# Feed-forward scores: two examples at a time in two row tiles, the causal mask by TensorE

### What does this kernel compute?

```python
qk = x @ Wqk + bqk
q, k = (qk[..., :Cx], qk[..., Cx:])
q = q.reshape(Bx, Tx, E, HD)
k = k.reshape(Bx, Tx, E, HD)
for e in range(E):                      # E = 3
    qe = q[:, :, e]
    ke = k[:, :, e]
    if e == 0:
        ...                             # qe = a convolution of three taps over the tokens
    att = jnp.einsum('btd,bsd->bts', qe, ke) * scale
    mask = jnp.arange(S)[None, :] > rows
    att = _masked_softmax(att, mask[None])
    ys.append(jnp.einsum('bts,bsd->btd', att, ve))
```

### What was edited?

The scores of an even example and the odd one after it are computed together, in even steps, in the step's second part (behind the transposes of z, ahead of the value products). Each of the two banks gets the mask by a product of a bf16 identity with the bf16 mask, and then three products of 64 rows: the bank of row tile 0 (rows 0 to 63) has expert 0 of both examples and expert 2 of the even one, that of row tile 1 (rows 64 to 127) has expert 1 of both and expert 2 of the odd one. ScalarE copies no mask any more; it writes expert 2's queries and keys with four activations of 64 partitions x 250, in the place of one of 128 x 500 and one of 64 x 500. In even steps it does the values and the turned probabilities ahead of the exponentials. VectorE takes both banks' maxima in even steps.

```diff
@@ -1226,15 +1226,15 @@
-    k2 = [sb(f"f_k2{i}", [128, G, S]) for i in range(2)]
+    k2 = [sb(f"f_k2{i}", [128, G // 2, S]) for i in range(2)]
-    qk2 = [sb(f"f_qk2{i}", [128, G, S]) for i in range(2)]
+    q2 = [sb(f"f_q2{i}", [128, G // 2, S]) for i in range(2)]
@@ -1310,28 +1310,31 @@
                     last = nc.tensor.transpose(B_ZT[:, n * S:(n + 1) * S], z[(j - ZT) % 2][:, n * 64:n * 64 + 128],
                                                ident[0:S, 0:S])
                 last.then_inc(p["zT"], 1)
+        def step1(t, j, i):
             b = t - SC
-            if there(b, BATCH):
+            if (j - SC) % 2 == 0 and there(b, BATCH):
                 u, s = (j - SC) % 8 // 4, (j - SC) % 4
-                first = isinstance(b, int) and b < 2
                 if opening(b):
                     pe.wait_ge(att_d["cbd"], BATCH)
                     pe.wait_ge(att_d["off"], NG)
                 if s == 0:
                     pe.wait_ge(a["tile"], 3 * groups(i, j, SC) + 3)
                     pe.wait_ge(d["conv"], 3 * groups(i, j, SC) + 3)
-                if first:
-                    if b == 1:
-                        pe.wait_ge(att_d["rn"], BATCH // 2)
-                    nc.tensor.matmul(B_S[b][0:S, 0:NE * S], identb[0:S, 0:S], causalb[:, :, :].rearrange("p e s -> p (e s)"),
+                if opening(b):
+                    pe.wait_ge(att_d["rn"], BATCH // 2)
+                else:
+                    pe.wait_ge(a["exp"], b)
+                for x in B_S:
+                    nc.tensor.matmul(x[0:S, 0:NE * S], identb[0:S, 0:S], causalb[:, :, :].rearrange("p e s -> p (e s)"),
                                      start=True, stop=False, skip_group_check=True)
-                else:
-                    pe.wait_ge(a["mask"], b - 1)
-                for e, (ql, kr) in enumerate([(q0c[u], k01[u]), (q1[u], k01[u]), (qk2[u], k2[u])]):
-                    last = nc.tensor.matmul(B_S[(j - SC) % 2][0:S, e * S:(e + 1) * S], ql[:, s, :], kr[:, s, :], start=False, stop=(e == NE - 1),
-                                            skip_group_check=True)
+
+                for n, x, operands in ((0, s, ((q0c, k01), (q1, k01))), (1, s + 1, ((q0c, k01), (q1, k01))),
+                                       (2, s // 2, ((q2, k2), (q2, k2)))):
+                    for w, (q, k) in enumerate(operands):
+                        rows = slice(HD * w, HD * (w + 1))
+                        last = nc.tensor.matmul(B_S[w][0:S, n * S:(n + 1) * S], q[u][rows, x, :], k[u][rows, x, :],
+                                                start=False, stop=(n == 2), skip_group_check=True)
                 last.then_inc(p["score"], 1)
-        def step1(t, j, i):
             b = t - MX
             if (j - MX) % 2 and there(b, BATCH):
                 if isinstance(b, int) and b == 1:
@@ -1402,6 +1405,21 @@
         return step, step1, step2
 
     def scalar(act):
+        def values(t, j, i):
+            b = t - VS
+            if there(b, BATCH):
+                u, s = (j - VS) % 8 // 4, (j - VS) % 4
+                act.wait_ge(p["v"], b + 1)
+                nc.scalar.activation(value(j - VS)[0:S, :], B_V[0:S, 0:DIM], ACT.Copy).then_inc(a["v"], 1)
+                nc.scalar.activation(hid[u][:, s, 0:NH], B_V[0:S, DIM:DIM + NH], ACT.Relu).then_inc(a["hid"], 1)
+
+        def turned(t, j, i):
+            b = t - PT
+            if there(b, BATCH):
+                act.wait_ge(p["probT"], b + 1)
+                nc.scalar.activation(probT[(j - PT) % 2][:, :, :], B_PT[0:SP, 0:NE * S].rearrange("p (e s) -> p e s", e=NE),
+                                     ACT.Copy).then_inc(a["probT"], 1)
+
         def step(t, j, i):
             b = t - ZT
             if there(b, BATCH):
@@ -1427,11 +1445,10 @@
                 elif n == 1:
                     nc.scalar.activation(k01[u][:, :, :], src, ACT.Identity, bias=f_bqk[:, 1:2]).then_inc(a["tile"], 1)
                 else:
-                    nc.scalar.activation(qk2[u][:, :, :], src, ACT.Identity, bias=f_bqs[:, 2:3], scale=SCALE)
-                    if isinstance(c, int) and c < 2:
-                        act.wait_ge(g["low"], c + 1)
-                    nc.scalar.activation(k2[u][0:HD, :, :], src[HD:128], ACT.Identity, bias=f_bqk[HD:128, 2:3])\
-                        .then_inc(a["tile"], 1)
+                    for odd, rows in ((0, slice(0, HD)), (1, slice(HD, 128))):
+                        nc.scalar.activation(q2[u][rows, :, :], src[0:HD, odd::2], ACT.Identity, bias=f_bqs[0:HD, 2:3], scale=SCALE)
+                        last = nc.scalar.activation(k2[u][rows, :, :], src[HD:128, odd::2], ACT.Identity, bias=f_bqk[HD:128, 2:3])
+                    last.then_inc(a["tile"], 1)
             b = t - MX
             if (j - MX) % 2 and there(b, BATCH):
                 act.wait_ge(p["mix"], pairs(i, j, MX) + 1)
@@ -1441,34 +1458,26 @@
             if (j - LG - 2) % 4 == 0 and there(b, BATCH):
                 act.wait_ge(g["shift"], groups(i, j, LG + 2) + 1)
                 nc.scalar.activation(gexp[:, :, :], gexp[:, :, :], ACT.Exp).then_inc(a["gexp"], 1)
+            if (j - SC) % 2 == 0:
+                values(t, j, i)
+                turned(t, j, i)
             b = t - SC
             if there(b, BATCH):
                 u = (j - SC) % 2
-                act.wait_ge(d["nmax"], b + 1)
-                for e in range(NE):
-                    last = nc.scalar.activation(prob[u][:, e, 0:S], B_S[u][0:S, e * S:(e + 1) * S], ACT.Exp, bias=nmax[u][:, e:e + 1],
+                if u == 0:
+                    act.wait_ge(d["nmax"], b + 2)
+                for e, (w, n) in enumerate(((0, u), (1, u), (u, 2))):
+                    last = nc.scalar.activation(prob[u][:, e, 0:S], B_S[w][0:S, n * S:(n + 1) * S], ACT.Exp, bias=nmax[w][:, n:n + 1],
                                                 accum_out=prob[u][:, e, S:SP])
                 last.then_inc(a["exp"], 1)
-            b = t - VS
-            if there(b, BATCH):
-                u, s = (j - VS) % 8 // 4, (j - VS) % 4
-                act.wait_ge(p["v"], b + 1)
-                nc.scalar.activation(value(j - VS)[0:S, :], B_V[0:S, 0:DIM], ACT.Copy).then_inc(a["v"], 1)
-                nc.scalar.activation(hid[u][:, s, 0:NH], B_V[0:S, DIM:DIM + NH], ACT.Relu).then_inc(a["hid"], 1)
-            b = t - PT
-            if there(b, BATCH):
-                act.wait_ge(p["probT"], b + 1)
-                nc.scalar.activation(probT[(j - PT) % 2][:, :, :], B_PT[0:SP, 0:NE * S].rearrange("p (e s) -> p e s", e=NE),
-                                     ACT.Copy).then_inc(a["probT"], 1)
+            if (j - SC) % 2:
+                values(t, j, i)
+            if (j - SC) % 2:
+                turned(t, j, i)
             b = t - LG
             if (j - LG) % 4 == 0 and there(b, BATCH):
                 act.wait_ge(d["lsub"], groups(i, j, LG) + 1)
                 nc.scalar.activation(lexp[:, :, :], lexp[:, :, :], ACT.Exp).then_inc(a["lexp"], 1)
-            b = t - SC
-            if there(b, BATCH) and there(b + 2, BATCH):
-                act.wait_ge(a["exp"], b + 1)
-                nc.scalar.activation(B_S[(j - SC) % 2][0:S, 0:NE * S], causalb[:, :, :].rearrange("p e s -> p (e s)"),
-                                     ACT.Copy).then_inc(a["mask"], 1)
         return step
 
     def vector(dve):
@@ -1527,13 +1536,14 @@
         def step1(t, j, i):
             m, n, r, o, u = t - PT, t - ZT, t - SC, t - OA, j % 2
             um, un, ur = (j - PT) % 2, (j - ZT) % 8 // 4, (j - SC) % 2
-            if there(r, BATCH):
-                dve.wait_ge(p["score"], r + 1)
-                nc.vector.reduce_max(nmax[ur][:, :], B_S[ur][0:S, 0:NE * S].rearrange("p (e s) -> p e s", e=NE), AX, negate=True)\
-                    .then_inc(d["nmax"], 1)
             if there(t, BATCH):
                 dve.wait_ge(d["aggr"], t + 1)
                 nc.vector.tensor_scalar(vare[u][:, :], mv[u][:, 1:2], LN_EPS, None, ALU.add).then_inc(d["var"], 1)
+            if (j - SC) % 2 == 0 and there(r, BATCH):
+                dve.wait_ge(p["score"], pairs(i, j, SC) + 1)
+                for w in range(2):
+                    nc.vector.reduce_max(nmax[w][:, :], B_S[w][0:S, 0:NE * S].rearrange("p (n s) -> p n s", n=NE), AX, negate=True)\
+                        .then_inc(d["nmax"], 1)
             if there(n, BATCH):
                 s = (j - ZT) % 4
                 dve.wait_ge(a["zT"], n + 1)
@@ -1666,8 +1676,6 @@
                 nc.gpsimd.memset(x[:, :, 0:1], 0.0).then_inc(g["edge"], 1)
                 nc.gpsimd.memset(x[:, :, S + 1:S + 2], 0.0).then_inc(g["edge"], 1)
                 pool.wait_ge(g["edge"], 2 * ((t - 6) // 3) + 2)
-            if isinstance(t, int) and t in (7, 11):
-                nc.gpsimd.memset(k2[(t - 7) // 4][:, :, :], 0.0).then_inc(g["low"], 1)
         return step, clear
 
     return dict(sync=sync, tensor=tensor, scalar=scalar, vector=vector, gpsimd=gpsimd, stored=stored)
```

(6 more changed lines are left out.)

### What did one profiled run look like?

One profiled execution on the slowest core, in us unless ns is written; L12 is line 12 of the kernel. 1 busy time (PEld: TensorE's weight loads), 2 busy tenths in 40 slices (PEclk: granted clock), 3 DMA queues, 4 the chain that ended last, 5 costly groups with the idle time before them and its releaser, 6 DMA issues.

```text
span 621.4 us, 18542 instructions
## 1 busy us (share of the span) xinstructions
PE 573.5 (92%) x5359; PEld 461.7 (74%) x5359; DVE 509.9 (82%) x1618; ACT 508.1 (82%) x1547; POOL 326.2 (53%) x561
## 2 busy tenths in 40 slices
PE   5998679799999999999999989999999999999985
PEld 2654334577777777777777878888888888888874
DVE  1689878899899999998977788888888888888663
ACT  2889735888888888888889569889888888888883
POOL 2336874877677777777779343333333333333220
PEclk9999856999999999999999999999999999999999
DMA  4530000111111111111111000000000000000011
GB/s 122 122 81 17 5 2 1 14 15 16 14 13 13 13 13 13 13 14 13 13 15 15 12 0 14 26 27 26 28 25 25 23 22 25 25 25 26 26 32 39
DMA packets 71230, 15.24 MB, mean 25 GB/s; under 512 B 61535, under 2 KB 70884, under 8 KB 71176
## 3 DMA queue, kind: packets, MB, share of 16 engines
q1 hardware_dynamic: 70618, 14.49, 11.3%
q10 hardware_dynamic: 558, 0.14, 0.1%
HBM read 5.21 MB, written 6.14 MB: 18 GB/s over the span
## 4 chain that ended last, share of the span: by engine, by line
PE 64%; DVE 8%; ACT 8%; issue 4%; DMA 1%; POOL 1%; SPq 0%; ACTq 0%; DVEq 0%; POOLq 0%
PE bank L989 8%; PE bank L1386 8%; PE bank L1359 5%; PE bank L1331 5%; PE bank L873 5%; PE bank L977 4%; PE bank L1372 4%; PE bank L1400 3%; PE bank L881 3%; PE bank L1401 3%; PE bank L1346 3%; PE bank L933 2%; PE bank L888 2%; PE bank L1310 2%; ACT sq L1046 2%
## 5 line engine op out<-in xcount | busy, mean ns | idle before, releaser
L1187 POOL TENSOR_TENSOR kl<-kf,kh 125x768 f16<-125x768 f32 x64 | 105.2, 1643 | 9.4 <-POOL kh L1181 0.3
L1005 ACT ACTIVATE kf<-bank,ln 125x384 f32<-125x384 f32 x128 | 74.5, 583 | 22.3 <-PE bank L881 22.3
L1181 POOL CAST kh<-kf 125x768 f16<-125x768 f32 x64 | 52.8, 824 | 38.9 <-ACT kf L1005 23.3
L1449 ACT ACTIVATE f_prob<-bank,f_nmax 125x125 f32<-125x125 f32 x192 | 67.5, 362 | 4.6 <-DVE f_nmax L1532 3.9
L1660 POOL TENSOR_TENSOR f_rstd<-f_vare,neg_half 125x1 f32<-125x1 f32 x64 | 37.3, 583 | 64.2 <-DVE f_vare L1536 63.6
L1062 DVE TENSOR_REDUCE mx_all<-bank 125x384 f32 (+1 forms) x128 | 67.5, 549 | 3.7 <-PE bank L873 2.0
L989 PE MATMUL bank<-w_vo,rnT 84*125 84x192 f32 x256 | 58.0, 349 | 10.0 <-ACT rnT L1050 8.5
L1062 DVE TENSOR_REDUCE mxk<-bank 125x6 f32<-125x384 f32 x128 | 65.0, 548 | 1.0 <-PE bank L873 0.8
L989 PEld LDWEIGHTS bank<-w_vo,rnT 84*125 84x125 f32 x256 | 39.6, 187 | 22.8 <-ACT sq L1046 13.3
L873 PE MATMUL bank<-w_q,ysT_all 84*125 84x384 bf16 x128 | 45.0, 357 | 2.5 <-DVE mxk L1062 1.6
L1500 DVE TENSOR_TENSOR h_all<-bank,h_all 125x192 f32 (+1 forms) x64 | 22.7, 354 | 27.9 <-PE bank L1401 27.7
(11 more groups left out here) (244 smaller groups left out, 2107.3 us busy)
## 6 DMA issues: line engine op xcount, KB each, us to landing
out<-h_all SPq DMA_DIRECT2D x64, 93.8 KB
xg<-in_x SPq DMA_DIRECT2D x16, 195.3 KB
cbd<-csqz SPq DMA_DIRECT2D x128, 24.0 KB, 1.9
f_w<-in_f_w SPq DMA_DIRECT2D x1, 304.0 KB
f_w<-in_f_w SPq DMA_DIRECT2D x2, 152.0 KB
wqk_a<-in_wq SPq DMA_DIRECT2D x1, 144.0 KB
wqk_a<-in_wk SPq DMA_DIRECT2D x1, 144.0 KB
wv_a<-in_wv SPq DMA_DIRECT2D x1, 144.0 KB
```

What stands on the lines that cost most here:

```text
L1005: nc.scalar.activation(kf[u % 2][:, half * HALF:(half + 1) * HALF], B_X[half][0:S, 0:HALF], ACT.Exp, bias=ln4[0:S, :]).then_inc(a["ek"], 1)
L1181: nc.gpsimd.tensor_copy(kh[(j - KQ) % 2][0:S, :], kf[(j - KQ) % 2][:, :]).then_inc(g["kh"], 1)
L1187: nc.gpsimd.tensor_tensor(kl[(j - KQ) % 2][0:S, :], kf[(j - KQ) % 2][:, :], kh[(j - KQ) % 2][0:S, :], ALU.subtract).then_inc(g["kl"], 1)
L1449: last = nc.scalar.activation(prob[u][:, e, 0:S], B_S[u][0:S, e * S:(e + 1) * S], ACT.Exp, bias=nmax[u][:, e:e + 1], accum_out=prob[u][:, ...
```

### How long did it take before?

| | us |
|---|---|
| median of 3 runs (621.5 to 624.65) | 623.02 |
| the profiled execution's own time | 623.15 |
| its span in the profile | 621.4 |
| TensorE (PE) busy in the span | 573.5 (92%) |
| VectorE (DVE) busy | 509.9 (82%) |
| ScalarE (ACT) busy | 508.1 (82%) |
| GpSimd (POOL) busy | 326.2 (53%) |

### Faster or slower?

The edit cost 2.8% of the run time.

| | before | after |
|---|---|---|
| median, us (lowest to highest) | 623.74 (621.5 to 624.65, 4 runs) | 641.26 (639.59 to 642.49, 4 runs) |
| span of the profiled execution, us | 621.4 | 638.8 |
| TensorE busy, us (share) | 573.5 (92%) | 575.9 (90%) |
| VectorE busy | 509.9 (82%) | 516.0 (81%) |
| ScalarE busy | 508.1 (82%) | 496.4 (78%) |

The kernel became slower: the ratio is 1.0285, with a 95% interval of 1.0245 to 1.0324, or 17.5 us. TensorE does as much work as before, in a longer span. The clock has no part in it: it is at its full level (1.00) in the steady feed-forward before and after.

The account below looks back on a forecast made before the run. The prediction took TensorE to set the pace: 0.66 + 0.32 - 1.32 = -0.34 us per pair, -11 us in 32 pairs, less 1 to 2 us given back for short waits, gave 613.5 us, range 609.5 to 619.5 us.

Parts of the forecast that it names:

- the scores' cost on TensorE: Scores of a pair on TensorE: 1.32 us before, 0.66 us after, with six products of 64 rows running two by two.
- more than 10 us to spare in 100 us: Steady feed-forward: ScalarE and VectorE have over 10 us to spare, while TensorE is busy for 99.35 of 100 us.
- the 0.34 us that were forecast: TensorE's sum per pair: 0.66 us of scores + 0.32 us of masks - 1.32 us before = -0.34 us.
- The mask products: Two new bf16 products of 375 columns per pair on TensorE, counted at 0.32 us.
- Two row tiles overlap as column tiles do: Pair's scores on TensorE: two passes in 0.10 + 0.01 us, as with column tiles, so 0.66 us per pair.
- row tiles that don't overlap (633 us): Rival: each pass still takes 0.11 us, scores stay at 1.32 us, masks add 0.32 us per pair; slower overall had chance 0.08.
- 1 to 2 us for all such waits: Even steps: both maxima and late exponentials cause short waits for the next step's probabilities, giving back 1 to 2 us in all.

### Why was the prediction wrong?

Forecast were 613.5 us, 10 us less than before; measured were 641.26 us, 17.5 us more (ratio 1.0285, 1.0245 to 1.0324).

**The main cause.** The scores of an example used to stand on TensorE between one step's output product and the next step's mix. Both use the same bank, and the mix may start only when VectorE has added the output product to the residual. The 0.66 us of scores covered that. With the scores of a pair in even steps, only 0.22 us of transposes are left in front of the mix in odd steps, and TensorE sits idle there for 0.57 us on average, 20.4 us over the whole execution. In the kernel before, it waited there once in 200 us, for 0.3 us. With the values' products (0.74 us) issued ahead of the mix and nothing else changed, the kernel took 628.4 us instead of 641.3: 12.9 of the 17.5 us came back, about 3 of them, by an estimate, because the turn from the mix's tiles back to the whole array got 0.08 us cheaper in that order.

**Two parts of that wait.** One is bare latency: where VectorE is free, the add and the signals around it take 0.55 us, from the end of the output product to the start of the mix, and the transposes cover only 0.22 us of it. The other is that the add comes late, since VectorE has both of a pair's maxima in the even step. With the add put first in VectorE's step the kernel took 638.8 us; with the second maximum of a pair taken over only 8 of each 125 columns as well it took 630.8 us, and the wait was 0.36 us on average. With the values first on top of both it took 621.9 us, the time before.

**The step that failed.** The prediction took the scores' cost on TensorE for their cost on the chain: 1.32 us per pair before, 0.66 after, and the whole difference saved. It looked at what the chain contained, and not at what the scores hid: what the next product waits for once they are gone was not asked. It also read more than 10 us to spare in 100 us on VectorE and ScalarE as slack in every step, and VectorE's even step, with both maxima in it, holds the add that the mix needs. By the starts of the transposes of z, an odd step took 4.34 us on average before and 4.37 after, where 0.66 us were counted as saved; an even step took 3.67 us before and 4.19 after, 0.52 us more, where 0.32 us were counted. So the odd steps make 0.69 us of the miss per pair, 0.57 us of it the wait in front of the mix, and the even steps 0.20 us. Together that is 0.89 us per pair, about 28 us in 32 pairs; the forecast was off by 27.8 us. Single steps of the trace say the same: an odd step runs on TensorE from transposes to mix in 485.23 - 484.41 = 0.82 us after, and one pair later in 493.73 - 492.67 = 1.06 us, against 479.66 - 478.70 = 0.96 us before.

**The even steps.** A second term was left out of the sum: the turns between the whole array and the tiles. In the kernel with the values' products ahead of the mix, where the chain stays on TensorE in this stretch, an even step is this (L1310 is the transposes of z, L1328 the masks, L1335 the scores, L1346 the values, L1375 the transposes of the probabilities):

```profile
475.32 0.21 PE bank L1310 x2
475.53 0.32 PE bank L1328 x2
475.85 0.85 PE bank L1335 x12
476.70 0.73 PE bank L1346 x5
...
477.45 0.36 PE bank L1375 x3
...
479.50 0.21 PE bank L1310 x2
```

and in the kernel before this (L1359 is the values, L1372 the transposes of the probabilities; the scores' 0.66 us stand behind the first line):

```profile
475.23 0.21 PE bank L1310 x2
...
476.10 0.54 PE bank L1359 x5
...
476.67 0.51 PE bank L1372 x3
...
478.86 0.21 PE bank L1310 x2
```

4.18 us against 3.63. The scores in row tiles took 0.85 us and not 0.66, and the values' products right behind them 0.73 us and not 0.54: each of these turns between the whole array and tiles cost 0.19 us. Against that the transposes of the probabilities take 0.15 us less. That was a wait and no work: in the kernel before, their weights' load starts 0.11 us behind the end of VectorE's multiplication that makes these probabilities (475.99 + 0.54 = 476.53), and 0.27 us behind the load in front of it, and it is the same 0.11 us in the next even step (484.39 and 484.50):

```profile
475.99 0.54 DVE L1512 TENSOR_TENSOR f_prob<-f_prob,f_mixw 125x378 f32<-125x378 f32 x1
476.37 0.14 PEld L1361 LDWEIGHTS bank<-f_bparts,onesb 128*125 128x125 bf16 x1
476.64 0.31 PEld L1372 LDWEIGHTS bank<-ident,f_prob 125*126 125x126 f32 x3
```

So the even step grew by 0.32 + 0.19 + 0.19 - 0.15 = 0.55 us. The odd step behind it took 483.01 - 479.50 = 3.51 us with the values first, against 483.09 - 478.86 = 4.23 before: the scores' 0.66 us less, and some of the 0.08 us by which that order makes the turn out of the mix cheaper. Together that is 7.86 - 7.69 = 0.17 us less per pair, and without the 0.15 us of waiting 0.02 us, which the changed kernel, whose turn out of the mix is the dearer one, doesn't have either. So TensorE's own work did not shrink by the 0.34 us that were forecast: the two turns (0.38 us) ate them. That fits the 621.9 us, the time before, that the kernel took with the waits for the add nearly gone. The Trainium skill, "TensorEngine Tiling (Array Packing)", section Key Properties, says that a change of the tiling mode drains TensorE; the rows agree, with 0.19 us lost at each turn around the scores.

**What was right.** The mask products cost the 0.32 us per pair that was counted. Two row tiles overlap as column tiles do, two passes in 0.11 us; the way to a slower kernel that was named, row tiles that don't overlap (633 us), was not the one taken. That the mask products are not the cause of the loss was shown by leaving them out: 637.8 us in place of 641.3, and 626.5 in place of 628.4 with the values first. That ScalarE ends its exponentials late in even steps was foreseen, with 1 to 2 us for all such waits. VectorE's wait for them is in the trace (7.1 us in 17 times from 380 to 610 us), but with the add put ahead of it only 2.4 us came back: neither VectorE's chain to the add nor the add's to the mix was followed.

**What stays open.** With the values first the kernel still took 628.4 us, against 621.9 for the kernel before in the same set of runs. Its largest wait of TensorE is the one for the add again (5.2 us in 14 times from 400 to 600 us). How what is left splits between the add's latency, VectorE and ScalarE was not separated; that run and the one with all three edits only show that VectorE's even step and the place of the add hold nearly all of it.

### What carries over to other kernels?

Before work is moved within an engine's order, ask what it hides: name the product behind it, and every wait that this product will meet when it starts earlier, down to banks that are shared with a result still being read. Where work is gathered for pairs, add up the even and the odd step of each engine apart, and follow the chain through each; mean busy shares (86 to 89% here) showed slack that the even steps didn't have. And count a turn in and one out (0.19 us each here) for a block of tiled products that takes only 0.66 us.

### What did the runs show of the hardware?

- Two fp32 products of 64 rows in two row tiles, with a bank each, start 0.01 us apart and repeat every 0.11 us, the pace of a single 128-row pass of 125 columns.
- A block of products right behind a change between the whole array and row tiles took 0.19 us longer in the chain: 0.85 us for twelve passes in pairs, where six single passes took 0.66, and 0.73 us in place of 0.54 for the whole-array products behind them. Behind the mix, which runs in column tiles, the same products took 0.73 us too, but three transposes only 0.47 in place of 0.36.
- From the end of a product to the start of the next one, with one VectorE operation of 0.37 us in between, 0.55 us went by.
- ScalarE's activation of 64 partitions x 250 took 0.47 us and one of 64 x 500 took 0.67 us: halving the elements saved under a third, so four small ones cost more than the two that they replaced (1.9 us against 1.4).
